# Stacks of q and k loaded ahead of attention, 128-row clearing, causal triangle added by VectorE, and moved slices in a two-layer transformer kernel

### Which function is being tuned?

```python
h = token_layer(x);  h = concat([h, txt], axis=1)
h = h + attn0(layernorm(h))      # softmax(q @ k.T * scale) @ v, low-rank projections
h = h + ffn0(layernorm(h))       # gate softmax, top 6 of 64, experts, shared expert
# layer 1, attention
scores = jnp.einsum('bhqd,bhkd->bhqk', q, k) * scale
causal = jnp.triu(jnp.ones((s, s), dtype=bool), k=1)
scores = jnp.where(causal[None, None], -jnp.inf, scores)
attn = jax.nn.softmax(scores, axis=-1)
out = jnp.einsum('bhqk,bhkd->bhqd', attn, v)
h = h + (out @ wo + bo)
h = h + ffn1(layernorm(h))       # top 2 of 8, experts, shared expert
```

### What was edited?

The clearing of one sum buffer is written as 128 partitions with 20 rows each and a rest of 104 rows, where it was 111 partitions with 24 rows each. `qst` and `kst` are allocated once for the whole kernel, their rows of ones are filled at the end of the token layer, and the stacks of the first two images are loaded from within the projection phases, half an image at a time, after the stores of images 2, 3, 5 and 6. The scores of attention 1 are laid right-aligned in their banks, the triangle is added to the three diagonal blocks by one VectorE operation per head in place of three matmuls, and the maxima start after it; the shifted scores keep their matmul. The bias of layer 1's output projection is added to h by GpSimd in `rotary_qkv` in place of a one-row matmul in attention 1. Slices move: sums one head later than their product, positions of routed rows one slice later, indirect writes of attention 0 one per head over more heads, and two more of them at the end.

```diff
@@ -104,12 +104,14 @@
 
 def clear_sums(sp, t):
 
-    sp.dma_start(t.sum0[1][0:T, :].rearrange("(g p) d -> p g d", p=TP), t.blank[0:TP, 0:D].unsqueeze(1).to_broadcast([TP, G, D])).then_inc(t.sem.cleared, 16)
+    whole = T // 128
+    sp.dma_start(t.sum0[1][0:128 * whole, :].rearrange("(p m) d -> p m d", p=128), t.blank[:, 0:D].unsqueeze(1).to_broadcast([128, whole, D])).then_inc(t.sem.cleared, 16)
+    sp.dma_start(t.sum0[1][128 * whole:T, :], t.blank[0:T - 128 * whole, 0:D]).then_inc(t.sem.cleared, 16)
     for d in (*t.sum0, t.out):
         sp.dma_start(d[T:T + PAD, :].rearrange("(m p) d -> p m d", p=128), t.blank[:, 0:D].unsqueeze(1).to_broadcast([128, PAD // 128, D])).then_inc(t.sem.cleared, 16)
 
 
-SUMS_CLEARED = 16 * 4
+SUMS_CLEARED = 16 * 5
 
 
...
@@ -440,6 +443,9 @@
                     pool.wait_ge(placed[n % 2], per_image * (n // 2))
                 nc.gpsimd.tensor_tensor(image[n % 2][:, :, :], scale[:, :, :], gb[:, 1, :].unsqueeze(1).to_broadcast([128, IT, D]),
                                         ALU.add).then_inc(biased, 1)
+            pool.wait_ge(biased, B)
+            nc.gpsimd.memset(t.kst[MAXROW:MAXROW + NPART, :, :, :], 1.0).then_inc(stack_ones, 1)
+            pool.wait_ge(stack_ones, 1)
 
 
...
@@ -581,9 +587,8 @@
         @block.sync
         def _(sp):
             t.clear_old(sp)
-            with sp.Fori(0, B) as n:
-                for c in cut:
-                    c.store(sp, n)
+            for n in range(B):
+                store_and_load(sp, t, cut, t.sem.stacks0, n)
             for c in cut:
                 sp.wait_ge(c.stored, 16 * B)
...
 
 
-def attention_beside(nc, t, name, causal, side, new_sem, ctx):
+RING, HALVES, N_STACK = 2, NH // NHALF, 2 * NSLOT
+
+
+def load_stacks(sp, t, stack_loaded, n, half):
+
+    sp.wait_ge(stack_loaded, 16 * N_STACK * (HALVES * n + half))
+    heads = slice(NHALF * half, NHALF * half + NHALF)
+    for slots, which, dst in ((Q_SLOTS, 0, t.qst), (K_SLOTS, 1, t.kst)):
+        for r, part in enumerate(slots):
+            sp.dma_start(dst[HD * r:HD * r + HD, ds(n % RING, 1), heads, :].rearrange("d a h n -> d (a h) n"),
+                         t.split[ds(n, 1), which, part, HD * NHALF * half:HD * NHALF * (half + 1), :].rearrange("b (h d) n -> d (b h) n", d=HD)).then_inc(stack_loaded, 16)
+
+
+def store_and_load(sp, t, cut, stack_loaded, n):
+
+    for c in cut:
+        c.store(sp, n)
+    ahead = {2: (0, 0), 3: (0, 1), 5: (1, 0), 6: (1, 1)}
+    if n in ahead:
+        m, half = ahead[n]
+        for c in cut:
+            sp.wait_ge(c.stored, 16 * (m + 1))
+        load_stacks(sp, t, stack_loaded, m, half)
+
+
+def attention_beside(nc, t, name, causal, side, stack_loaded, new_sem, ctx):
...
@@ -708,13 +737,16 @@
     rsum = sb("_rsum", [TP, NT, NGROUP])
     values = [sb(f"_values{u}", [TP, NT, NHALF, VW]) for u in range(halves)]
     oT = sb("_oT", [128, S])
+    if causal:
+        after_set = sm("_after_set")
+        after = sb("_after", [TP, TP])
     att = sb("_att", [TP, NT, D])
     p_s = ps("_ps", [TP, NT, 512])
     p_t = ps("_pt", [TP, n_banks, 512])
     p_o = ps("_po", [128, 512])
     p_r = p_o[0:TP, 0:NT * NGROUP * VW].rearrange("p (j h d) -> p j h d", j=NT, h=NGROUP)
     side.begin(nc, t, att, o_free, new_sem, sb, ps)
-    n_stack = 2 * NSLOT
+    n_stack = N_STACK
     chunks = [(32 * k, min(32, TP - 32 * k)) for k in range(4)]
     AHEAD = 4
     LAST = side.SLICES - (NH - AHEAD)
...
+            def load_again(n, half):
+
+                sp.wait_ge(t_made, NT * (NH * (n - ring) + NHALF * (half + 1)))
+                load_stacks(sp, t, stack_loaded, n, half)
 
             def rows_of_maxima(n, half):
                 m = halves * n + half
@@ -770,13 +796,9 @@
                     if first:
                         rows_of_maxima(it, half)
                     if more:
-                        load_stacks(it + 1, half)
-
-            load_stacks(0, 0)
+                        load_again(it + 1, half)
+
             side.sync_loads(sp)
-            load_stacks(0, 1)
-            for half in range(halves):
-                load_stacks(1, half)
             t.clear_old(sp)
             batch(0, True, False, False)
             batch(1, True, True, False)
...
@@ -790,13 +812,16 @@
 
         @block.gpsimd
         def _(pool):
-            nc.gpsimd.memset(kst[MAXROW:MAXROW + NPART, :, :, :], 1.0).then_inc(ones_set, 1)
-            pool.wait_ge(ones_set, 1)
             nc.gpsimd.memset(mparts[:, :, :], 0.0).then_inc(ones_set, 1)
+            if causal:
+                nc.gpsimd.memset(after[:, :], 0.0).then_inc(after_set, 1)
+                pool.wait_ge(after_set, 1)
+                nc.gpsimd.affine_select(after[:, :], after[:, :], [[-1, TP]], ALU.is_ge, -1e30, base=0,
+                                        channel_multiplier=1).then_inc(after_set, 1)
             for half in range(halves):
-                pool.wait_ge(ones_set, 2 + half)
+                pool.wait_ge(ones_set, 1 + half)
                 nc.gpsimd.memset(values[half][:, :, :, HD:VW], 1.0).then_inc(ones_set, 1)
-            pool.wait_ge(ones_set, 4)
+            pool.wait_ge(ones_set, 3)
 
             def copy_values(n, half):
 
...
@@ -835,13 +860,9 @@
 
                     pe.wait_ge(s_max, NT * m + j + 1)
                     w = TP * (j + 1) if causal else S
-                    mm = nc.tensor.matmul(p_s[:, j, 0:w], qst[0:KROWS, ds(n % ring, 1), h, TP * j:TP * j + TP].rearrange("p a n -> p (a n)"),
-                                          kst[0:KROWS, ds(n % ring, 1), h, 0:w].rearrange("p a n -> p (a n)"),
-                                          start=True, stop=not causal, skip_group_check=causal)
-                    if causal:
-                        mm = nc.tensor.matmul(p_s[:, j, TP * j:w], t.identb[0:TP, 0:TP], t.above[:, 0, :],
-                                              start=False, stop=True, skip_group_check=True)
-                    mm.then_inc(s_made, 1)
+                    nc.tensor.matmul(p_s[:, j, 512 - w:512], qst[0:KROWS, ds(n % ring, 1), h, TP * j:TP * j + TP].rearrange("p a n -> p (a n)"),
+                                     kst[0:KROWS, ds(n % ring, 1), h, 0:w].rearrange("p a n -> p (a n)"),
+                                     start=True, stop=True).then_inc(s_made, 1)
 
             def shifted_scores(n, h, tiles):
                 m = NH * n + h
...
@@ -964,10 +985,16 @@
                 if h == 0:
 
                     dve.wait_ge(max_cut, halves * n)
+                if causal:
+                    dve.wait_ge(s_made, NT * (NH * n + h + 1))
+                    diagonal = p_s[:, :, 512 - TP:512]
+                    nc.vector.tensor_tensor(diagonal, diagonal, after[:, :].unsqueeze(1).to_broadcast([TP, NT, TP]), ALU.add).then_inc(s_masked, 1)
+                    dve.wait_ge(s_masked, NH * n + h + 1)
                 for j in range(NT):
                     w = TP * (j + 1) if causal else S
-                    dve.wait_ge(s_made, NT * (NH * n + h) + j + 1)
-                    nc.vector.tensor_reduce(nmax[:, j, h:h + 1], p_s[:, j, 0:w], AX_X, ALU.max, negate=True).then_inc(s_max, 1)
+                    if not causal:
+                        dve.wait_ge(s_made, NT * (NH * n + h) + j + 1)
+                    nc.vector.tensor_reduce(nmax[:, j, h:h + 1], p_s[:, j, 512 - w:512], AX_X, ALU.max, negate=True).then_inc(s_max, 1)
 
             def cut_maxima(n, half):
                 m = halves * n + half
...
@@ -1035,7 +1064,7 @@
     SLICES = 16
     VECTOR_STEPS = 29
     POOL_STEPS = 1
-    TURN_ATT, RANK, OUT, INVERT, NORM, TURN_X, LOGITS, UP, DOWN, SHARE = 0, 1, 2, 4, 6, 7, 8, 9, 12, 14
+    TURN_ATT, RANK, OUT, SUM, INVERT, NORM, TURN_X, LOGITS, UP, DOWN, PLACE, SHARE = 0, 1, 2, 3, 4, 6, 7, 8, 9, 12, 13, 14
 
     def __init__(self, io):
         self.io = io
...
@@ -1128,13 +1157,13 @@
             t.pool.did(nc.gpsimd.tensor_scalar(self.var[:, :], self.mv[:, :, 1], EPS, None, ALU.add))
             t.pool.wait()
             nc.gpsimd.tensor_tensor(self.rstd[:, :], self.var[:, :], t.half[0:TP, 0:NT], ALU.pow).then_inc(self.rstd_ready, 1)
-        if k > self.DOWN:
-            self.scatter(pool, m, 2 * (k - self.DOWN - 1), 2)
-        if k < 6 and (not isinstance(m, int) or m > 0):
-            self.scatter(pool, m - 1, 6 + 2 * k, 2)
+        if k > self.PLACE:
+            self.scatter(pool, m, 2 * (k - self.PLACE - 1), 2)
+        if k < 12 and (not isinstance(m, int) or m > 0):
+            self.scatter(pool, m - 1, *((4 + 2 * k, 2) if k < 2 else (6 + k, 1)))
 
     def pool_end(self, pool):
-        self.scatter(pool, B - 1, 6, NT * K0 - 6)
+        self.scatter(pool, B - 1, 4, NT * K0 - 4)
         pool.wait_ge(self.sent, 16 * NT * K0 * B)
 
     def tensor_begin(self, pe):
...
@@ -1186,6 +1215,7 @@
                 mm.then_inc(made, 1)
         if k == self.DOWN:
             pe.wait_ge(self.g_ready, len(CHUNKS0) * (m + 1))
+        if k == self.PLACE:
             pe.wait_ge(self.taken_ready, m + 1)
```

(66 more changed lines are left out.)

### What does the profiler show before the change?

One profiled execution on the slowest core, in us unless ns is written; L12 is line 12 of the kernel. 1 busy time (PEld: TensorE's weight loads), 2 busy tenths in 40 slices (PEclk: granted clock), 3 DMA queues, 4 the chain that ended last, 5 costly groups with the idle time before them and its releaser, 6 DMA issues. The chain is left out here.

```text
span 2211.1 us, 38242 instructions
## 1 busy us (share of the span) xinstructions
PE 1785.7 (81%) x10643; PEld 1272.6 (58%) x10644; DVE 896.2 (41%) x2739; ACT 598.5 (27%) x1426; POOL 572.6 (26%) x504
## 2 busy tenths in 40 slices
PE   8917559989998537998485589999999858999997
PEld 6703224555554327887242466666666557888886
DVE  5505356776674312333474455445443210111111
ACT  1102215444445102222232143333334111111211
POOL 3202200444445543445112001111111111111211
PEclk9855558998898768999687589999999788999999
DMA  4333463444440008998364543322320056555654
GB/s 115 127 117 89 95 83 43 63 51 42 46 46 11 9 9 219 271 264 214 92 119 81 97 49 49 58 42 38 54 39 20 20 203 220 165 162 152 182 166 108
DMA packets 207341, 222.79 MB, mean 101 GB/s; under 512 B 58487, under 2 KB 181769, under 8 KB 198692
## 3 DMA queue, kind: packets, MB, share of 16 engines
q1 hardware_dynamic: 157204, 199.35, 37.6%
q0 software_dynamic: 50064, 22.52, 7.1%
HBM read 159.61 MB, written 78.57 MB: 108 GB/s over the span
## 5 line engine op out<-in xcount | busy, mean ns | idle before, releaser
L932 ACT ACTIVATE a_probs<-a_pt 111x333 f32<-111x333 f32 (+2 forms) x768 | 280.9, 401 | 453.7 <-PE a_pt L859 236.2
L970 DVE TENSOR_REDUCE a_nmax<-a_ps 111x1 f32<-111x333 f32 (+2 forms) x768 | 299.0, 440 | 234.5 <-PE a_ps L842 132.7
L855 PE MATMUL a_pt<-a_qst,a_kst 99*111 (+3 forms) x768 | 223.9, 336 | 51.1 <-DMA a_qst<-rowmax 29.4
L1117 POOL DMA_INDIRECT disp<-a_r_row_now,a_r_slots x144 | 195.6, 1358 | 236.9 <-ACT a_r_row_now L1236 158.0
L838 PE MATMUL a_ps<-a_kst,a_qst 96*111 (+3 forms) x768 | 211.7, 352 | 55.9 <-DMA a_kst<-split 52.6
L855 PEld LDWEIGHTS a_pt<-a_qst,a_kst 99*111 (+1 forms) x768 | 108.5, 145 | 203.8 <-issue 131.1
L2159 PE MATMUL e_ph<-e_xT,e_w 128*128 128x128 f32 x1568 | 188.5, 279 | 20.1 <-DMA e_w<-in_ew 19.0
L2159 PEld LDWEIGHTS e_ph<-e_xT,e_w 128*128 128x128 f32 x1568 | 181.2, 193 | 35.4 <-issue 30.8
L2171 PE MATMUL e_py<-e_w2s,e_g 128*128 x784 | 184.0, 389 | 0.0
L838 PEld LDWEIGHTS a_ps<-a_kst,a_qst 96*111 (+1 forms) x768 | 113.3, 150 | 108.1 <-POOL a_values L798 40.0
L2273 POOL DMA_INDIRECT out<-e_y,e_who x49 | 75.8, 1547 | 346.4 <-DVE e_y L2249 343.1
(11 more groups left out here) (292 smaller groups left out, 2565.4 us busy)
## 6 DMA issues: line engine op xcount, KB each, us to landing
e_w<-in_ew SPq DMA_DIRECT2D x49, 1024.0 KB, 5.6
e_w<-in_w SPq DMA_DIRECT2D x64, 352.0 KB
a_qst<-split SPq DMA_DIRECT2D x192, 83.2 KB, 3.5
a_kst<-split SPq DMA_DIRECT2D x192, 83.2 KB, 4.7
e_w<-in_w SPq DMA_DIRECT2D x64, 176.0 KB
disp<-empty SPq DMA_DIRECT2D x8, 1284.0 KB, 8.3
e_x<-disp SPq DMA_DIRECT2D x64, 160.5 KB, 4.3
e_w2s<-in_ew SPq DMA_DIRECT2D x8, 1024.0 KB, 8.7
```

Source lines behind the costliest of these rows:

```text
L855: mm = nc.tensor.matmul(p_t[:, bank, q0:S], kst[:, ds(n % ring, 1), h, TP * i:TP * i + TP].rearrange("p a n -> p (a n)"), qst[:, ds(n % ri ...
L932: nc.scalar.activation(probs[h % (2 * NGROUP)][:, i, q0:S], p_t[:, (NT * h + i) % n_banks, q0:S], ACT.Exp).then_inc(exp_made, 1)
L970: nc.vector.tensor_reduce(nmax[:, j, h:h + 1], p_s[:, j, 0:w], AX_X, ALU.max, negate=True).then_inc(s_max, 1)
L1117: self.nc.gpsimd.indirect_dma_start(t.disp0, bass.IndirectOffsetOnAxis(ap=self.slots[:, j, k:k + 1], axis=0), self.row_now[:, j, :], None, ...
```

### What were the times without the change?

| | |
|---|---|
| time, median of 3 | 2201.02 us (2198.58 to 2204.53) |
| profiled execution | 2212.89 us, span 2211.1 us |
| busy over the span | PE 1785.7 (81%), PEld 1272.6, DVE 896.2 (41%), ACT 598.5 (27%), POOL 572.6 (26%) |
| TensorE clock granted | 0.845 of full speed on average |
| 120 to 160 us (between token layer and projections 0) | PE 0.00 busy, DMA share 0.31, then 0.20 |
| 260 to 280 us (into attention 0) | PE 0.52 of 20, POOL 11.04, DMA share 0.82 |
| 745 to 830 us (end of attention 0) | PE 28.53 of 85, POOL 47.86 |
| 1190 to 1217 us (into attention 1) | PE 4.42 of 27, POOL 11.68 |
| 1300 to 1660 us (middle of attention 1) | PE 337.12 of 360, DVE 179.24, ACT 122.27, clock 0.93 |

### What did the forecast say?

DMA issue was taken to bound the token layer's end, data waits the attention starts, and TensorE the second attention. Terms 30 + 40 + 70 + 5 - 8 = 137 us took 2201 to 2064, stated as 2070 us, range 2030 to 2115.

### Faster or slower?

The edit saved 3.8% of the run time.

The changed kernel takes 2117.77 us (median of 4, 2113.17 to 2118.45) against 2199.82 us (median of 4) for the kernel before. The ratio is 0.9619, with a 95% interval of 0.9598 to 0.9639: faster by 82 us, where 130 us had been forecast. The two profiled executions lie further apart, with spans of 2211.1 and 2116.6 us, so the differences of the stages add up to 94 us and not to 82.

| stage | before, us | after, us | difference |
|---|---|---|---|
| token layer and clearing | 168.4 | 142.5 | -25.9 |
| projections 0, with the start of attention 0 | 111.1 | 101.0 | -10.1 |
| attention 0 (first score product to first expert) | 558.1 | 515.8 | -42.3 |
| experts 0 | 230.6 | 228.4 | -2.2 |
| projections 1, with the start of attention 1 | 149.0 | 141.5 | -7.5 |

A forecast was written before the change was run, and what follows sets the result against it.

The forecast's parts named there:

- the clearing: End of the token layer: clearing by 128 rows spreads packets over more DMA engines and unblocks the issue, 30 us off.
- the early stacks: Start of both attention phases: loads issued during the projections gain 40 of 82 us of TensorE's waits and the kst fill.
- the triangle and the bias: Second attention: mask products (83 us) and bias products (16 us) leave TensorE, 99 us becoming 70 us net.
- the moved slices: Slices of work moved to later heads: save about 5 us of TensorE's waits.
- The failed term: Second attention: 384 mask products go, 83 us; VectorE's additions, some 64 us, stay mostly hidden; most of 70 us net.
- The bias products: Second attention: 48 bias products leave TensorE, 16 us by their rows.
- The delay of the stores that was feared: End of the projection phases: last stores must land beside 4 MB more of loads, so only 40 of 82 us gained.
- What was to be given back: Two more indirect writes ending the first attention and GpSimd's additions between the phases cost 8 us.
- The strongest way to a slower kernel: Second attention: VectorE's addition and maxima set the pace, 1 us for each of 128 heads, near 2300 us; slower 0.03.

### Why was the prediction right in direction and wrong in size?

The forecast was 2070 us, with a range of 2030 to 2115; the kernel took 2117.77 us, from 2199.82. The sum was 30 us for the clearing, 40 for the early stacks, 70 for the triangle and the bias, 5 for the moved slices, and 8 given back: 137 us. The 70 failed, and the price of the moved slices was too small.

**The failed term: the triangle moved to VectorE was to bring most of 70 us, and it costs 25.** The prediction took 384 mask products at some 216 ns, as their rows show, 83 us, and 48 bias products at 16 us, and called TensorE the limit of attention 1 because it was busy 337 of 360 us. It took VectorE's addition as mostly hidden, at 29 us. With the triangle by VectorE as in the change, attention 1 took 579.4 us; with the three products per head put back and the addition gone, it took 558.0 us, and the kernel was 25 us faster (bound 10; ratios to the kernel before 0.9503 and 0.9619). With both the products and the addition, it took 595.3 us. So the products cost 15 us in all (bound 9), 39 ns each, and the addition 40 us (bound 12). This is the main cause of the miss.

*Why the products were cheap.* A matmul's row gives its time from start to modelled end, and neighbours overlap. At full clock the score products started 0.22 us apart with a mask product between them or without; from the first of them to the next kind of work it was 0.63 us without mask products and 0.67 us with three. The price of taking a product out is the shift in the start of what comes behind it, not its row. That shift, 0.04 us per head, makes some 5 us over 128 heads at full clock, by this estimate; the rest of the 15 us was not traced to a row. At the same mean clock of 0.84, TensorE was busy 17 us more with the products than without, though their rows add up to 92 us there. The Trainium skill, "Perfetto Trace Analysis", section "Identifying the Most-Contended Engine", says that matmul busy share is not a good measure of how near a kernel is to its roofline, because matmuls are pipelined. The trace agrees that it misleads here, with 17 us of busy time for 92 us of rows. The page adds that pipelined instructions look smaller in the trace; here a product's row was longer than what its removal gave back.

*Why the addition was dear.* It was to be hidden, as VectorE was half busy. But the scores of a head wait for the maxima of the head before, so it lengthens a loop. In the first image, which runs alone, a head took 2.15 in place of 1.21 us, and the image 14.6 us more; the prediction had put 10 there. In the steady part the price shows where VectorE has most to do: at the head that cuts the maxima and, since the change, also takes the sum, TensorE waited 3.1 us in each image, 15.5 us in five; with the triangle by products the same five waits took 7.9 us. With the sum alone moved back by one head, the waits vanished and attention 1 took 569.4 us, 10 less, although five images in its middle gave back only 6 of the 15.5 us, at a lower clock. So the new place of the sum in attention 1 was a loss of its own, which the prediction did not weigh.

**The bias products** were taken with the mask at their rows. Their removal was not tried alone. The middle of attention 1 took 323.6 us before, at a mean clock of 0.93, and 323.2 us with the triangle by products and the bias gone, at 0.90. What they gave back is not separated from the lower clock and the moved slices.

**The clearing** was put at 30 us. Undone, it cost 22 us (bound 14), and the traces show 26 us; the mechanism was right. Before, 0.20 of the DMA engines' time was busy at 73 GB/s while the issue stood; after, 0.93 at 313 GB/s. The Trainium skill, "DMA: Bandwidth & Descriptors", section "Why a DMA increments its semaphore by 16 and not by 1", says that a DMA is spread over the largest number of engines, up to 16, that divides the slowest dimension (of size above 1) of both sides. By this rule 111 partitions give 3 of 16, an estimated share of 0.19, and 128 give all 16; the trace agrees, with 0.20 and 0.93.

**The early stacks** were put at 40 us, with the fill of the ones rows. The loads alone undone cost 31 us (bound 9), with waits of 44.4 us for kst and 20.7 us for the maxima rows back. The loads' share was about right; the fill was not tried alone. The delay of the stores that was feared did not show: the normalizations of projections 0 span 72.2 us in both kernels, and 10 us were gained between the start of these projections and the first scores.

**What was to be given back**, 8 us for two more indirect writes at the end of attention 0 and for GpSimd's additions between the phases, was too much as far as the traces show: the end of attention 0 became 9 us shorter, and the normalizations of projections 1, beside which the additions run, span 103.6 us against 102.7.

**The moved slices of attention 0** were put at 5 us. Undone, they cost 16 us (bound 9), and 23 us in the stage. In stretches of equal work TensorE was idle for 20.7 us with the old slices and for 11.8 with the new. Before the change TensorE waited 24.6 us for normalized rows and 7.3 for the mask of routed rows, more than the 5 us. At the end of the stage the longest wait for normalized rows is 16.5 us with the old slices and 10.1 with the new. In the code GpSimd's part of the last image's normalization stands behind fewer indirect writes now; that this shortened the wait was not tested alone.

**The strongest way to a slower kernel** had been VectorE's chain setting the pace of attention 1 with 1 us per head. The chain was real, 0.9 us per head in the first image, but with other work beside it only one head in sixteen stopped TensorE.

The parts that were undone one by one account for 22 + 31 + 16 - 25 = 44 us of the 82. The other 38 us (the fill, the bias products, the other slices of attention 1, and what parts give only together) were not taken apart. That the time came out only 3 us outside the range is luck: the triangle alone was some 95 us off, less what the bias gave, and gains that were forecast too small or not taken apart made up for some 40 us of it. The changed kernel with both the products and the earlier sum, which these runs suggest, was not tried.

### What carries over to other kernels?

Price a matmul that you take out by the start-to-start distance of its neighbours with and without it, not by its row: here it was worth 39 ns (bound 23) against a row of 216 ns. Before moving work to a half-idle engine, ask whether it enters a loop that the busy engine waits on, and look at the one step in which that engine already has most to do. Look at the number of partitions of a large DMA, as it can block the queue that issues the next ones: behind a write from 111 partitions the next two took 36 us to issue, while with 128 partitions all of the blank writes took 9.

### What did the runs show of the hardware?

The granted clock in attention 1 did not rise when stalls went. In the changed kernel a stretch of 14 to 17 us at 1.2 GHz follows the 3.1 us wait of each image. With that wait gone the stretch was still there. The time at the lower level in the middle five images, worked out from the mean clock of each, was about 45 us before the change (0.93), 72 in the changed kernel (0.89), 65 with the triangle by products alone (0.90), 81 with products and addition (0.88), and 84 with the sum one head earlier (0.87). So the 3.1 us wait is not what sets the stretch by itself. All four kernels with the bias products gone and other slices of attention 1 moved show the longer stretches, whichever way the triangle is added; which of the parts that they share lengthened them stays open. Attention 0 with the same code took 507.9 to 517.6 us in five profiled executions of different kernels, so a difference of less than about 10 us in that stage says nothing by itself.
